# Two-layer network on one core: keys before queries, expert blocks as straight code, causal mask as a selection on GpSimd

### Which function is being tuned?

```python
# mixture: of 9 experts, 2 per token, widths 128 -> 352 -> 128
gate = silu(einsum('th,ehi->tei', xf, Wg))
hidden = gate * einsum('th,ehi->tei', xf, Wu)
out = einsum('tei,eih,te->th', hidden, Wd, cw)
# attention: h = 16 heads, s = 8
k = _ln((x @ Wk.T).reshape(b, t, h, s), kln_w, kln_b)
q = _ln((x @ Wq.T).reshape(b, t, h, s), qln_w, qln_b)
v = (x @ Wv.T).reshape(b, t, h, s)
dot = einsum('bqhs,bkhs->bhqk', q, k) * scalefactor
dot = where(triu(ones((t, t)), k=1), -inf, dot)
out = einsum('bhqk,bkhs->bqhs', softmax(dot), v).reshape(b, t, e) @ Wu.T
```

### What was edited?

1. Expert blocks: TensorE's program for the 72 blocks is written out instead of looped, and the number of the next block's expert is read behind the gate and up products of this one. The other engines keep their loops.
2. Head norm: GpSimd and ScalarE work on the keys first and on the queries behind them, in halves; the reciprocal root comes ahead of the third exponential, and the copies ahead of the fourth. TensorE turns the keys as soon as they are there, and waits for the queries only before it turns those.
3. Causal mask: scores_k lose their three mask products per group. Behind the exponential GpSimd sets the probabilities of masked keys to 0 in the two diagonal blocks of each head, with two selections of 128x512 per group, and the values product waits for both.
4. The four arrivals of x share two semaphores instead of four.

```diff
             def pool_turn(i, half, p, E, F, M, P1, G, A):
+                def causal(g):
+                    if E:
+                        pool.wait_ge(c_P, i * 4 + g + 1)
+                        for diagonal in (pt[:, g % 2, 0:2, 0:4:2, :].rearrange("p b j k -> p (b j) k"), pt[:, g % 2, 2, :, :]):
+                            pool.affine_select(out=diagonal, in_=diagonal, compare_op=ALU.is_ge, fill=0.0, base=0,
+                                               pattern=[[0, 4], [1, P]], channel_multiplier=-1).then_inc(c_M, 1)
...
+                causal(0)
                 if E:
                     parts(i, p, (half + 1) * (16 * WC // D))
+                causal(1)
                 if P1:
-                    p1_pool(i + 2, p)
+                    p1_pool(i + 2, p, 1, 1)
+                causal(2)
+                if P1:
+                    p1_pool(i + 2, p, 2, 0)
                     p1_low(i + 2, p)
+                causal(3)
...
                 out_copy(1)
-                exp(2)
                 if P1:
...
                     act.activation(rq[:, :, :], rql[:, :, :], ACT.Exp, scale=-0.5).then_inc(c_rq, 1)
+                exp(2)
                 out_copy(2)
...
-                exp(3)
...
-                    act.wait_ge(c_wb, b2 + 1)
-                    for dst, c, o in ((qs, 0, 0), (ks, 1, 0), (qs, 0, S), (ks, 1, 2 * S)):
-                        ins = act.activation(dst[:, p, :, :, o:o + S], heads4(nq[:, 0, :, :], c), ACT.Copy)
-                        if o == 0 and c == 1:
-                            ins.then_inc(c_nh, 1)
-                    ins.then_inc(c_dup, 1)
+                    for n, dst, c, again in ((1, ks, 1, 2 * S), (2, qs, 0, S)):
+                        act.wait_ge(c_wb, b2 * 2 + n)
+                        act.activation(dst[:, p, :, :, 0:S], heads4(nq[:, 0, :, :], c), ACT.Copy).then_inc(c_nh, 1)
+                        act.activation(dst[:, p, :, :, again:again + S], heads4(nq[:, 0, :, :], c), ACT.Copy).then_inc(c_dup, 1)
+                exp(3)
                 out_copy(3)
...
-            with pe.Fori(1, NBLK // 4 - 1) as it:
-                for u in range(4):
...
+            expert = {0: expert_of(0)}
+            for b in range(NBLK + 2):
                 if b + 1 < NBLK:
                     x_T(b + 1, (b + 1) % 4, (b + 1) // 4 + 1)
                 if b < NBLK:
-                    e = up(b, b % 2)
-                if b - 1 < NBLK:
+                    up(b, b % 2, expert[b])
+                if b + 1 < NBLK:
+                    expert[b + 1] = expert_of(b + 1)
+                if 1 <= b <= NBLK:
                     h_T(b - 1, (b - 1) % 2)
...
                             o = bank[c].rearrange("p (j k) -> p j k", j=2)
-                            pe.matmul(o[:, :, 0:P], identb[:, :], msk[:, 1, 0:2, :], start=True, stop=False,
-                                      skip_group_check=True)
...
-                        pe.matmul(bank[2], identb[:, :], msk[:, 1, :, :], start=True, stop=False, skip_group_check=True)
...
                 def values(g):
                     if E:
-                        pe.wait_ge(c_P, i * 4 + g + 1)
+                        pe.wait_ge(c_M, (i * 4 + g + 1) * 2)
...
                 if M:
-                    pe.wait_ge(c_dup, b1 + 1)
-                    pe.wait_ge(c_lo, b1 + 1)
+                    pe.wait_ge(c_dup, b1 * 2 + 1)
+                    pe.wait_ge(c_lo, b1 * 2 + 1)
...
                     turned(ks, 1 - p, 3, range(4)).then_inc(c_T3, 1)
...
+                    pe.wait_ge(c_dup, b1 * 2 + 2)
+                    pe.wait_ge(c_lo, b1 * 2 + 2)
                     turned(qs, 1 - p, 5, range(4)).then_inc(c_T, 1)
```

More of the change, by code:

```diff
@@ L207, in bass_two_layers @@
         idr = sb2("idr", [P, 3, P], F32R)
-        mskf = sb2("mskf", [P, 2, P], F32)
-        msk = sb2("msk", [P, 2, 4, P], BF16)
+        mskf = sb2("mskf", [P, P], F32)
+        msk = sb2("msk", [P, 4, P], BF16)
         cst = sb2("cst", [P, 2, 6], F32)
@@ L265, in bass_two_layers @@
         NU = NP2 + 1
-        x_in = [sem(f"x_in{i}") for i in range(4)]
+        x_in, x_rest = sem("x_in"), sem("x_in_rest")
         small_in = sem("small_in")
@@ L329, in bass_two_layers @@
         u_hlp = sem("e_hl_pool")
-        pool_h, u_sg0 = sem("pool_h"), sem("e_silu_shared")
+        pool_h, u_sg0, c_M = sem("pool_h"), sem("e_silu_shared"), sem("probs_masked")
         def pieces(eng, turn):
@@ L374, in heads4, with over_both @@
             return v[:, :, c * D:(c + 1) * D].rearrange("p u (h s) -> p u h s", h=H)
-        def over_tiles(w):
-            return w[:, :, :, :].rearrange("p c h s -> p (c h s)").unsqueeze(1).broadcast_to([P, 2, 2 * D])
+        def over_both(w, c):
+            return w[:, c, :, :].rearrange("p h s -> p (h s)").unsqueeze(1).broadcast_to([P, 2, D])
         def turns(turn, eng):
@@ L392, in _ @@
                 n = NT // 4
-                sp_.dma_start(x_res[:, i * n:(i + 1) * n, :], x_tok[:, i * n:(i + 1) * n, :]).then_inc(x_in[i], 16)
+                sp_.dma_start(x_res[:, i * n:(i + 1) * n, :], x_tok[:, i * n:(i + 1) * n, :]).then_inc(x_rest if i else x_in, 16)
             for o, src in ((0, W1), (D, W2), (D + N, W3)):
@@ L562, in _ @@
             own.done(pool.memset(identb[:, :], 0.0))
-            own.done(pool.memset(mskf[:, :, :], 0.0))
+            own.done(pool.memset(mskf[:, :], 0.0))
             own.done(pool.memset(ks[:, :, :, :, :].bitcast(F32), 0.0))
@@ L568, in _ @@
                                         base=0, pattern=[[-1, P]], channel_multiplier=1))
-            own.done(pool.affine_select(out=mskf[:, 0, :], in_=mskf[:, 0, :], compare_op=ALU.is_ge, fill=-BIG,
+            own.done(pool.affine_select(out=mskf[:, :], in_=mskf[:, :], compare_op=ALU.is_ge, fill=-BIG,
                                         base=0, pattern=[[-1, P]], channel_multiplier=1))
-            own.done(pool.affine_select(out=mskf[:, 1, :], in_=mskf[:, 1, :], compare_op=ALU.is_ge, fill=-BIG,
-                                        base=0, pattern=[[1, P]], channel_multiplier=-1))
             own.done(pool.memset(ks[:, :, :, :, KS:KS + 2].bitcast(F32), 1.0))
@@ L576, in _, with p1_pool @@
             pool.sem_inc(c_const, 1)
-            def p1_pool(b, p):
+            def p1_pool(b, p, n, c):
                 pool.wait_ge(c_rq, b + 1)
[L581 to L587, removed]
+                cols = slice(c * D, (c + 1) * D)
+                pool.tensor_tensor(heads4(nq[:, 0, :, :], c), heads4(cen[:, :, :], c),
+                                   rq[:, :, c * H:(c + 1) * H].unsqueeze(3).broadcast_to([P, 2, H, S]),
+                                   op=ALU.mult).then_inc(c_n, 1)
+                pool.wait_ge(c_n, b * 2 + n)
+                pool.tensor_tensor(nq[:, 1, :, cols], nq[:, 0, :, cols], over_both(lnw, c), op=ALU.mult).then_inc(pool_w, 1)
+                pool.wait_ge(pool_w, b * 2 + n)
+                pool.tensor_tensor(nq[:, 0, :, cols], nq[:, 1, :, cols], over_both(lnb, c), op=ALU.add).then_inc(c_wb, 1)
             def p1_low(b, p):
@@ L593, in p1_low @@
                     pool.memset(qs[:, p, :, :, KS:KR].bitcast(F32), 0.0)
[L594 to L598, removed]
+                for n, dst, c, o in ((1, ks, 1, S), (2, qs, 0, 2 * S)):
+                    pool.wait_ge(c_nh, b * 2 + n)
+                    apart(pool, pool_passed)
+                    pool.tensor_tensor(dst[:, p, :, :, o:o + S], heads4(nq[:, 0, :, :], c),
+                                       dst[:, p, :, :, 0:S].bitcast(F32), op=ALU.subtract).then_inc(c_lo, 1)
             def p2_pool(b, p):
@@ L928, in _ @@
             dve.memset(stv[R1:P, :, JC - 1, :], 0.0)
-            dve.wait_ge(x_in[0], 16)
+            dve.wait_ge(x_in, 16)
             dve.wait_ge(consts, 1)
@@ L991, in dve_pieces @@
                     if isinstance(k, int):
-                        for i in range(1, 4):
-                            dve.wait_ge(x_in[i], 16)
+                        dve.wait_ge(x_rest, 16 * 3)
                 if one:
@@ L1250, in dve_turn @@
                     dve.wait_ge(c_const, 1)
-                    for which in range(2):
-                        for j in range(4):
-                            ins = dve.tensor_copy(msk[:, which, j, :], mskf[:, which, :])
+                    for j in range(4):
+                        ins = dve.tensor_copy(msk[:, j, :], mskf[:, :])
                     ins.then_inc(c_w, 1)
@@ L1504, in x_T @@
                 pe.wait_ge(xb_in[u], 16 * loads)
-                if not isinstance(b, int) or b > 0:
+                if b > 0:
                     pe.wait_ge(xl_r, b)
@@ L1509, in expert_of, with up @@
             def expert_of(b):
[L1510 to L1518, removed]
+                return pe.value_load(blk_e[0:1, b:b + 1], min_val=0, max_val=E1 - 1)
+            def up(b, v, e):
+                pe.wait_ge(xl_r, b + 1)
                 for o, hi, lo in ((bank[4 + v], wgh, wgl), (bank[6 + v], wuh, wul)):
@@ L1524, in up @@
                 ins.then_inc(gu_r, 1)
```

(35 more changed lines are left out.)

### What does the profiler show before the change?

One profiled execution on the slowest core, in us unless ns is written; L12 is line 12 of the kernel. 1 busy time (PEld: TensorE's weight loads), 2 busy tenths in 40 slices (PEclk: granted clock), 3 DMA queues, 4 the chain that ended last, 5 costly groups with the idle time before them and its releaser, 6 DMA issues.

```text
span 1294.4 us, 21517 instructions
## 1 busy us (share of the span) xinstructions
PE 1007.4 (78%) x6258; PEld 794.9 (61%) x6305; DVE 894.6 (69%) x2124; ACT 705.8 (55%) x1313; POOL 466.1 (36%) x459
## 2 busy tenths in 40 slices
PE   2323219989943789989989983999999999999998
PEld 1222218888832566666666662767677777777776
DVE  4777646666644677787878645676777878786765
ACT  3334104444422466666766651677676767676665
POOL 0276650000036454545554323233333333333333
PEclk9766559999976799999999997899999999999999
DMA  7000021111120011010100000000000000000000
GB/s 223 1 32 32 32 64 48 52 55 51 54 66 17 17 25 26 22 30 17 34 18 25 10 1 0 1 1 9 1 10 1 9 3 8 5 4 9 1 9 9
DMA packets 56564, 33.36 MB, mean 26 GB/s; under 512 B 16128, under 2 KB 54432, under 8 KB 56480
## 3 DMA queue, kind: packets, MB, share of 16 engines
q1 hardware_dynamic: 52384, 23.96, 6.7%
q0 software_dynamic: 4096, 8.40, 2.3%
HBM read 20.73 MB, written 11.60 MB: 25 GB/s over the span
## 4 chain that ended last, share of the span: by engine, by line
PE 62%; DVE 9%; issue 9%; ACT 9%; POOL 8%; DMA 1%; SPq 1%; DVEq 0%; POOLq 0%; ACTq 0%
PE ps L1824 5%; PE ps L1803 4%; PE ps L1826 4%; PE ps L1825 4%; PE ps L1804 4%; PE ps L1805 4%; PE ps L1812 4%; PE ps L1590 3%; PE ps L1521 3%; ACT pt L776 2%; PE ps L1542 2%; PE ps L1543 2%; POOL xs L524 2%; PE ps L1522 2%; PE ps L1523 2%
## 5 line engine op out<-in xcount | busy, mean ns | idle before, releaser
L656 POOL TENSOR_TENSOR hl<-h,hh 128x512 fp32r<-128x512 f32 x128 | 168.0, 1313 | 317.6 <-ACT hh L896 317.6
L1417 DVE TENSOR_TENSOR h<-sg,ps 128x512 f32<-128x512 f32 x256 | 174.0, 680 | 110.2 <-ACT sg L884 108.6
L884 ACT ACTIVATE sg<-ps 128x512 f32<-128x512 f32 x256 | 153.1, 598 | 99.5 <-PE ps L1805 98.6
L896 ACT ACTIVATE hh<-h 128x512 fp32r<-128x512 f32 (+1 forms) x264 | 165.2, 626 | 13.6 <-DVE h L1417 13.2
L1228 DVE TENSOR_REDUCE nm<-ps 128x4 f32<-128x512 f32 (+1 forms) x128 | 116.4, 951 | 28.2 <-PE ps L1631 27.8
L1812 PE MATMUL ps<-cwT,selr 128*128 128x512 f32 x256 | 103.3, 404 | 16.5 <-DVE h L1417 16.5
L776 ACT ACTIVATE pt<-ps 128x1536 f32<-128x1536 f32 x64 | 92.8, 1450 | 37.9 <-PE ps L1611 37.9
L1824 PE MATMUL ps<-hh,wh 128*128 128x512 f32 x256 | 102.8, 401 | 2.4 <-POOL hl L656 1.0
L1803 PE MATMUL ps<-xh,wh 128*128 128x512 f32 x256 | 103.7, 405 | 0.0
L1424 DVE TENSOR_TENSOR hl<-h,hh 128x512 fp32r<-128x512 f32 (+1 forms) x136 | 94.5, 695 | 12.3 <-ACT hh L896 12.3
L1804 PE MATMUL ps<-xl,wh 128*128 128x512 f32 x256 | 101.7, 397 | 0.0
(11 more groups left out here) (295 smaller groups left out, 2732.3 us busy)
## 6 DMA issues: line engine op xcount, KB each, us to landing
xb<-xs SPq DMA_DIRECT2D x72, 64.0 KB, 1.8
ys<-yb SPq DMA_DIRECT2D x72, 64.0 KB, 1.5
x_res<-in_L_attn_x_dram SPq DMA_DIRECT2D x4, 512.0 KB, 6.1
wst<-in_L_ffn_W_up_dram SPq DMA_DIRECT2D x32, 64.0 KB, 2.2
wst<-in_L_ffn_W_down_dram SPq DMA_DIRECT2D x32, 64.0 KB, 2.0
out_dram<-y SPq DMA_DIRECT2D x8, 256.0 KB, 2.3
stg<-in_L_ffn_Wg_dram SPq DMA_DIRECT2D x1, 1584.0 KB, 9.3
stu<-in_L_ffn_Wu_dram SPq DMA_DIRECT2D x1, 1584.0 KB, 13.3
```

Source lines behind the costliest of these rows:

```text
L656: pool.tensor_tensor(hl4[:, u % 3, :], h4[:, u % 3, :], hh4[:, u % 3, :].bitcast(F32), op=ALU.subtract).then_inc(u_hlp, 1)
L884: act.activation(sg4[r, u % 3, :], bank[u % 3][r, :], ACT.Silu).then_inc(u_sg, 1)
L896: act.activation(hh4[r, u % 3, :], h4[r, u % 3, :], ACT.Copy).then_inc(u_hh, 1)
L1417: dve.tensor_tensor(h4[:, u % 3, :], sg4[:, u % 3, :], bank[3 + u % 2][:, :], op=ALU.mult).then_inc(u_h, 1)
```

### How fast was the old version?

| what | us |
|---|---|
| median of 3 executions | 1295.81 (1295.77 to 1301.32) |
| profiled execution, its own time | 1296.13 |
| its span in the trace | 1294.4 |
| TensorE busy, whole span | 1007.4 (78%) |
| VectorE, ScalarE, GpSimd busy | 894.6, 705.8, 466.1 |
| stretch 190 to 356 us (expert blocks): TensorE, VectorE, ScalarE, GpSimd busy | 151.85, 100.31, 76.03, 0.00 |
| stretch 420 to 780 us (attention): the same | 318.94, 267.38, 224.57, 162.53 |
| exponential of one group (128x1536), mean of 64 | 1.45 |

### What happened to the run time?

The kernel now needs 4.0% more time.

| kernel | median us | runs |
|---|---|---|
| before | 1301.04 | 10 |
| changed | 1351.83 (1345.69 to 1355.49) | 9 |

The ratio is 1.0395, with a 95% interval of 1.0375 to 1.0414: the change costs some 50 us. The median of before is now that of ten executions; the 1295.81 us ahead of the prediction was that of three. The span of the profiled execution is 1352.9 us, against 1294.4 before: 58.5 us more, where the medians differ by 50.8.

A forecast was written before the change was run, and what follows sets the result against it. The prediction took TensorE at full clock to bind both the expert blocks and the attention. From 1296 us it took 12 us off for the expert blocks and added 30 us for the attention: 1314 us, range 1280 to 1332 us.

The forecast's parts named there:

- The keys-first order: Attention: shortens the old chain through the normalisation to the next turn, which no longer ends last; no size given.
- The direction: Whole kernel: slower by over 0.5%, chance 0.7.
- The expert blocks: Expert blocks: written out, with reads behind the products, most of TensorE's 14.5 us idle time goes, 12 us less.
- The mask products: Attention scores: dropping three per group saves about 0.5 us, up to 2 us a turn, part where ScalarE's copies bind.
- TensorE binds: Expert blocks and attention: TensorE limits both stages at full clock.
- The third selection pair: Attention: the keys' normalisation on GpSimd holds the third selection, so TensorE waits some 1.8 us more.
- The fourth exponential: Attention, ScalarE: it stands behind four copies and comes some 2 us later.
- The wait for the last selection pair: Attention, end of a turn: the fourth exponential's selection adds 1.3 us before the last values product.
- The net growth of a turn: Attention: gains and losses together lengthen a turn by about 2 us.
- The last two turns: Attention: two lighter turns, counted with 14 full ones in the +30 us.
- The way to the other side: Selections hide, earlier normalisation and removed masks save 1 us a turn, experts 12 us: near 1268 us; faster 0.2.

### Why the prediction failed in its size

The main cause of the outcome is the causal selection on GpSimd. It lies in the chain exponential, selection, values product: without it, and with nothing else changed, the kernel takes 1289.0 us instead of 1351.8, so it costs 62.8 us. In the old order of the attention, in place of the mask products, it costs 41.3 us (1275.8 to 1317.1 us). The straight expert blocks alone, with the expert's number read behind the products, give 27.2 us back. The keys-first order costs 12.8 us with the mask still on TensorE (1275.8 to 1288.6 us), and 34.7 us with the selections (1317.1 to 1351.8 us): some 22 us of the loss come only from the two together, and no single split of the 76 us between them is the true one. The direction was forecast and the chain named; 1314 us was 38 us short, 5 of them because the sum started from 1296 us, the median of three executions, where that of ten is 1301.

The expert blocks were to give 12 us, taken from 14.5 us of TensorE's idle time. They gave 27.2 us. The term was mis-sized since the idle time of the product rows leaves out what follows a stop: 0.28 us of idle time was followed by a first product that counted 0.42 us and not 0.16. The weight loads' idle time in the same waits was 22.0 us and nearer to the truth.

The mask products were to give up to 2 us a turn, with a part hidden. They gave nothing in the keys-first order: leaving the selections out too, the kernel takes 1289.0 us without the products and 1288.6 us with them. TensorE was 89% busy in the turns with them (252.4 of 283.9 us), and 16.1 us less work in twelve turns became 16 us of waits for exponentials, transposed queries and row maxima. So "TensorE binds", on which this term rested, was not so in the attention with the keys first.

The third selection pair was to stand behind the keys' normalisation and hold TensorE some 1.8 us more. The wait grew from 1.08 to 3.45 us, and with the pair ahead of the keys it was still 2.59: the mechanism is right, and the place behind the keys is worth 14.0 us, 1.0 us a turn and not 1.8.

The fourth exponential was to come 2 us later because of ScalarE's four copies. This step failed: put ahead of them, twelve turns take 8.0 us less, 0.7 us a turn. From the third values product to the fourth exponential it is 5.8 us in the changed kernel and 4.2 before; 1.1 of the 1.6 us are TensorE's products between them, which run longer at a granted clock of 0.67, and 0.5 the copies. The wait for the last selection pair, put at 1.3 us, is 1.51 us.

The net growth of a turn was put at 2 us, and it was 4.9 us (22.41 to 27.29). That is the step that moved the sum most. Its terms as listed, 1.8, 2 and 1.3 us against at most 2, make 3.1 us at least and not 2. What they left out is this. First, the second values product waits as well, 0.87 us. Second, long waits are followed by a lower clock of TensorE: behind the 3.45 us wait the granted clock was 0.67 for 5.1 us, and over twelve turns TensorE was busy 247.3 us with the selections and 236.3 us without, for the same products, some 0.9 us a turn. Third, GpSimd's work collides with VectorE's, and the keys-first order was put at no cost. It costs 1.3 us a turn by itself (22.40 to 23.66 us). VectorE was busy 231.0 us over twelve turns instead of 210.2; operations of 0.17 and 0.18 us took 0.45 and 0.72 us while a GpSimd operation ran. In the changed kernel two pairs of VectorE operations that lengthened from 0.59 and 0.76 to 1.25 and 1.20 us stand on the chain that ended last, in the turn read 1.1 us longer together. With the selections in the old order VectorE was busy longer too, 228.0 us, but there the chain of a turn runs through the exponential, the selection and GpSimd's normalisation, and the turn took 23.74 us in most cases. No run took the collision away by itself, so its share of the loss is read from the chains and argued, not shown. It is not the whole price of the order either: of the 15.1 us that twelve turns grew by it, 7.4 are TensorE's products running longer at a granted clock of 0.98 instead of 1.00, and 7.7 are waits.

The last two turns were called lighter, some 1 us each by the sum. From the thirteenth added result to the last, three turns, the time grew by 12.2 us, 4.1 us a turn. Another 8.2 us came between the expert blocks and the first added result.

The way to the other side, 1268 us, rested on selections that hide behind products of the next group. TensorE runs in the written order, with one group's scores between an exponential and its values product, about 1 us without the mask; the exponential alone takes 1.45 us and the pair another 1.22.

### What carries over to other kernels?

Before an operation is moved from a busy engine to an idle one, look at whether its new place is in series with the chain: eight operations a turn of 0.66 us each, on an engine that was idle half of the time, cost 41 us in one order of the rest and 63 us in another, and taking away the products that they replaced gave nothing, on an engine that was 89% busy. Price a stop of TensorE by more than the idle time of its rows: in the rows read here another 0.26 us followed. Look at what a moved operation will run beside, and whether what it lengthens lies on the chain: VectorE was busy some 18 to 21 us longer in both orders of the attention with the selections, and in the turns read only with the keys first did its lengthened operations stand on the chain. Time the parts of a compound change one by one, and in more than one order: here a part worth 27 us was shipped with two that lost 76, of which 22 only together.

### What did the runs show of the hardware?

VectorE and GpSimd held each other up. In a turn of the changed kernel, two operations for xc took 1.25 us while GpSimd's operation of L613 ran, and a selection pair took 1.50 us, where others took 1.22, while VectorE worked on cen:

```profile
583.07 1.28 POOL L613 TENSOR_TENSOR wl<-wst,wh 128x512 fp32r<-128x512 f32 x1 [0.18 <-POOL wh L610]
583.44 1.25 DVE L1289 TENSOR_SCALAR xc<-x_res,cmv,crs 128x128 f32<-128x128 f32 x2
...
584.61 0.68 DVE L1295 TENSOR_REDUCE ms<-zs 128x64 f32<-128x512 f32 x1
584.75 1.50 POOL L622 TENSOR_SCALAR_AFFINE_SELECT pt<-pt 128x512 f32<-128x512 f32 x2 [0.39 <-ACT pt L789]
585.32 1.20 DVE L1298 SCALAR_TENSOR_TENSOR cen<-ms,zs 128x256 f32<-128x256 f32 x2
...
591.14 0.29 DVE L1229 TENSOR_TENSOR oo<-ps,rc 128x128 f32<-128x128 f32 x1
```

Before, the pairs for xc and cen took 0.59 and 0.76 us. A reduction beside a selection kept its length (L1295, 0.68 us in both kernels), as did the row maxima (1.82 us) and the operation with one of its inputs in PSUM (L1229, 0.29 us beside a selection). By the Trainium skill, page "SBUF — State Buffer", section "SBUF: two separate sides", GpSimd shares a pair of ports with VectorE operations that have two inputs in SBUF (against a GpSimd operation that reads SBUF) or run in a mode with both ports, as an exclusive lock and not as divided bandwidth. The rows agree for the operations with two inputs in SBUF: cen, and in the keys-first kernel with the mask on TensorE one of 16 elements, 0.18 to 0.72 us. Held up as well are some with one tensor input from SBUF and scalars (nmh, xc); in which mode they ran, no row shows. The two of 16 elements end with GpSimd's operation, and the pairs some 0.3 us behind it (584.69 beside 584.35 us, and 586.52 beside 586.25 us).
